# Placing the long products beside even key tiles and the units of weighted sums one and three to a tile, in an attention and mixture-of-experts layer

## The diff under test

GpSimd's quarter moves from odd tiles (without 31) to even tiles (without 0). In the blocks, long pieces go beside even tiles and light ones beside odd tiles, and the same holds for the FFN jobs of all groups but the last two. Pieces move from chunks 0 and 1 to chunks 2 and 3. The units follow a new table: tile 2 has units in chunks 0 and 1, tile 3 in chunks 2 and 3, every other even tile one in chunk 1, every other odd tile three in chunks 0, 1 and 2. ScalarE takes a piece out of PSUM behind the exponential of its own tile number, formerly one tile earlier in its program, and the first layer norm's statistics move to tile 28 of the block before.

```diff
-SHARED = [tile % 2 == 1 and tile < TILES - 1 for tile in range(TILES)]
+SHARED = [tile % 2 == 0 and tile > 0 for tile in range(TILES)]
...
-PRE_AT = {6: "h1T", 7: "Q", 8: "K", 9: "V"}
-POST_AT = {4: "Wo", 11: "h2T", 14: "logits", 19: "prefix"}
+PRE_AT = {5: "h1T", 6: "Q", 8: "K", 10: "V"}
+POST_AT = {4: "Wo", 11: "h2T", 13: "logits", 19: "prefix"}
...
+STATS_AT = {0: 1, **{TILES * (n - 2) + 28: n for n in range(2, BLOCKS)}}
...
-    def take_tile(t):
-        while not is_free(t):
+    def take_tile(t, kind, spread):
+        while not is_free(t) or (spread and (t % 2 == 1) != (kind in LIGHT)):
             t += 1
         return t
...
+        spread = g < NG - 2
+        turned = at["xT", jobs[0]] = take_tile(tile, "xT", spread)
+        tile = turned + 1
         for j in jobs:
...
+            at["U", j] = take_tile(max(tile, turned + 1), "U", spread)
+            tile = at["U", j] + 1
+            if j + 1 in jobs:
+                turned = at["xT", j + 1] = take_tile(tile, "xT", spread)
+                if not spread:
+                    tile = turned + 1
+            at["Y", j] = take_tile(tile, "Y", spread)
+            tile = at["Y", j] + 1
...
+def unit_slots():
+    slots = {}
+    units = [(T, e) for T in range(NT) for e in range(2)]
+    done = 0
+    for T in range(TILES * BLOCKS + 3):
+        b, tile = divmod(T, TILES)
+        if T < 3:
+            continue
+        chunks = {2: (0, 1), 3: (2, 3)}.get(tile, (1,) if tile % 2 == 0 else (0, 1, 2))
+        for ch in chunks:
+            slots[T, ch] = units[done]
+            done += 1
+    assert done == 2 * NT
+    return slots
+
+UNITS = unit_slots()
...
-                    if T in PIECES and ch < 2:
-                        piece(*PIECES[T], ch)
-                    if 3 <= T < NT + 3:
-                        if tile == 3:
...
-                        elif tile == 4 and ch == 0:
...
-                            weighted(T - 4, 0)
-                            weighted(T - 4, 1)
-                        elif ch == 2:
-                            weighted(T - 3, 0)
-                        elif ch == 3:
-                            weighted(T - 3, 1)
-                    if tile == 2 and ch == 3 and 1 <= b <= BLOCKS:
+                    if (T, ch) in UNITS:
+                        of, e = UNITS[T, ch]
+                        if of % TILES == 0 and e == 0 and of > 0:
+                            pe.wait_ge(r_taken, of // TILES)
+                        weighted(of, e)
+                    if T in PIECES and ch >= 2:
+                        piece(*PIECES[T], ch - 2)
+                    if tile == 2 and ch == 1 and 1 <= b <= BLOCKS:
                         add_pool_sum(b - 1)
...
-                if T + 1 in PIECES and PIECES[T + 1][0] in BY_ACT:
-                    take(*PIECES[T + 1])
+                if T in PIECES and PIECES[T][0] in BY_ACT:
+                    take(*PIECES[T])
...
-                    if pre and at == (0, 1):
-                        dve.wait_ge(x_in, 16 * (i + 2))
-                        layer_stats("one", xin, i + 1)
-                    if ch == 1 and T in PIECES and PIECES[T][0] == "Y":
+                    if ch == 1 and T in STATS_AT:
+                        n = STATS_AT[T]
+                        dve.wait_ge(x_in, 16 * (n + 1))
+                        layer_stats("one", xin, n)
+                    if ch == 3 and T in PIECES and PIECES[T][0] == "Y":
                         take_y(PIECES[T][1])
...
-                    if post and at == (3, 0):
+                    if post and at == (2, 2):
                         weigh_values(b)
...
-                if pre and t == 1:
-                    inverse_deviation("one", i + 1)
-                if pre and t == 3:
-                    normalise("one", xin, xin, rows_of_batch(c1a_r, i + 1), rows_of_batch(sa_r, i + 1), i + 1)
+                if T - 1 in STATS_AT:
+                    inverse_deviation("one", STATS_AT[T - 1])
+                if T - 2 in STATS_AT:
+                    n = STATS_AT[T - 2]
+                    normalise("one", xin, xin, rows_of_batch(c1a_r, n), rows_of_batch(sa_r, n), n)
```

More of the change, by code:

```diff
@@ L57 @@
 ZERO_PARTS = 4
-PRE_AT = {6: "h1T", 7: "Q", 8: "K", 9: "V"}
-POST_AT = {4: "Wo", 11: "h2T", 14: "logits", 19: "prefix"}
+PRE_AT = {5: "h1T", 6: "Q", 8: "K", 10: "V"}
+POST_AT = {4: "Wo", 11: "h2T", 13: "logits", 19: "prefix"}
 PRE_PIECES = ("h1T", "Q", "K", "V")
 LIGHT = ("h1T", "h2T", "logits", "prefix", "xT")
+assert all((t % 2 == 1) == (kind in LIGHT) for at in (PRE_AT, POST_AT) for t, kind in at.items())
 BY_ACT = ("h1T", "Q", "K", "V", "h2T", "xT", "U")
 TABLE_READY = 26
+STATS_AT = {0: 1, **{TILES * (n - 2) + 28: n for n in range(2, BLOCKS)}}
 TAIL_BANKS = 3
@@ L715, in _ @@
                         scores(T, ch)
-                    if T in PIECES and ch < 2:
-                        piece(*PIECES[T], ch)
-                    if 3 <= T < NT + 3:
-                        if tile == 3:
-                            pass
-                        elif tile == 4 and ch == 0:
-                            if b > 0:
-                                pe.wait_ge(r_taken, b)
-                            weighted(T - 4, 0)
-                            weighted(T - 4, 1)
-                        elif ch == 2:
-                            weighted(T - 3, 0)
-                        elif ch == 3:
-                            weighted(T - 3, 1)
-                    if tile == 2 and ch == 3 and 1 <= b <= BLOCKS:
+                    if (T, ch) in UNITS:
[6 more added lines that the diff above has]
+                    if tile == 2 and ch == 1 and 1 <= b <= BLOCKS:
                         add_pool_sum(b - 1)
@@ L992, in _ @@
                         reduce_row(T - 1)
-                    if pre and at == (0, 1):
-                        dve.wait_ge(x_in, 16 * (i + 2))
-                        layer_stats("one", xin, i + 1)
-                    if ch == 1 and T in PIECES and PIECES[T][0] == "Y":
+                    if ch == 1 and T in STATS_AT:
[3 more added lines that the diff above has]
+                    if ch == 3 and T in PIECES and PIECES[T][0] == "Y":
                         take_y(PIECES[T][1])
-                    if post and at == (19, 1):
+                    if post and at == (19, 3):
                         take_prefix(b)
-                    if post and at == (3, 0):
+                    if post and at == (2, 2):
                         weigh_values(b)
-                    if post and at == (4, 1):
+                    if post and at == (4, 3):
                         residual(b)
-                    if post and at == (4, 3):
+                    if post and at == (5, 1):
                         wait_taken(dve, "Wo", b)
                         layer_stats("two", x1, b)
+                    if post and at == (13, 3):
+                        logits(b)
                     if post and at == (14, 0):
-                        logits(b)
-                    if post and at == (14, 1):
                         compare(b)
```

## What the kernel has to compute

```python
# x: (2, 4096, 256), cut into blocks of 256 rows x 16 heads = 4096 positions
h = layernorm(x) * (1 + ca) + sa
Q, K, V = h @ Wq + bq, h @ Wk + bk, h @ Wv + bv      # 16 heads of 16
scores = einsum('neax,nebx->neab', Q * scale, K)     # the reshape mixes rows and heads:
A = softmax(scores, axis=2)                          # each "head" is one block of 4096 positions
x = x + ga * ((A summed against V) @ Wo + bo)        # einsum('neab,neax->neax', A, V)
h = layernorm(x) * (1 + cb) + sb
x = x + gb * ffn(h)     # 8 experts 256 -> 512 -> 256 (relu), best 2 per row, residual, layernorm
```

## The kernel as it stood

| What | Value |
|---|---|
| Time, median of 3 runs | 5778.49 us (5777.81 to 5781.7) |
| Profiled execution, own time | 5775.78 us |
| Its span | 5774.0 us |
| Granted TensorE clock, mean | 0.961 of full speed |
| TensorE busy | 5047.1 us (87%) |
| VectorE busy | 5068.6 us (88%) |
| ScalarE busy | 4288.5 us (74%) |
| GpSimd busy | 3549.2 us (61%) |
| TensorE idle before the weighted sums (line 684), until the weights of line 1041 | 88.6 us |

### One profiled run, no edit

The page is one execution under the profiler, slowest core; times in us unless marked ns, Lnnn a source line. Parts: engine busy times, 40 slices in busy tenths (PEclk is TensorE's granted clock), DMA queues, the critical chain, the costliest instruction groups (busy, mean ns, idle before and its releaser), DMA issues.

```text
span 5774.0 us, 91809 instructions
## 1 busy us (share of the span) xinstructions
PE 5047.1 (87%) x31496; PEld 1913.2 (33%) x31496; DVE 5068.6 (88%) x10206; ACT 4288.5 (74%) x3386; POOL 3549.2 (61%) x4831
## 2 busy tenths in 40 slices
PE   3888889998899998999899998899889998899954
PEld 1222223442233322333233432343323342233434
DVE  3999999998999999988998989898898899988931
ACT  2888877877777777777777777787777787777831
POOL 1566665656765567555775567665686566765543
PEclk7999999999999999999999999999999999999988
DMA  4343224433344413444324432434334432344236
GB/s 111 93 112 72 32 30 93 91 88 66 77 96 88 102 44 81 104 92 89 54 79 91 106 77 49 95 92 88 73 63 103 90 92 59 81 94 90 84 119 196
DMA packets 500531, 495.98 MB, mean 86 GB/s; under 512 B 38112, under 2 KB 411232, under 8 KB 500064
## 3 DMA queue, kind: packets, MB, share of 16 engines
q1 hardware_dynamic: 487776, 456.54, 35.7%
q0 software_dynamic: 12288, 33.57, 1.8%
HBM read 363.09 MB, written 126.89 MB: 85 GB/s over the span
## 4 chain that ended last, share of the span: by engine, by line
PE 37%; DVE 22%; POOL 15%; issue 13%; DMA 6%; SPq 4%; ACT 3%; POOLq 0%; DVEq 0%; ACTq 0%
DVE E L818 19%; PE R L684 14%; PE S L673 13%; POOL pool_sum L1057 4%; DMA xs<-sorted_dram 4%; PE M L647 3%; PE M L636 2%; SPq L428 2%; ACT E L740 2%; POOL E L1055 2%; PE M L596 2%; POOL rz L1037 2%; POOL yg L1170 1%; POOL x L1096 1%; DMA E<-sorted_dram 1%
## 5 line engine op out<-in xcount | busy, mean ns | idle before, releaser
L818 DVE TENSOR_SCALAR_CACHE_REDUCE E<-S 128x1024 f32<-128x1024 f32 x4096 | 4823.5, 1218 | 448.9 <-PE S L673 432.2
L740 ACT ACTIVATE E<-E,row_min 128x4096 f32<-128x4096 f32 x1024 | 3801.4, 3714 | 626.4 <-DVE row_min L825 626.1
L673 PE MATMUL S<-qT,kT 128*128 128x512 bf16 x8192 | 2416.0, 386 | 274.4 <-DVE E L818 230.8
L684 PE MATMUL R<-E,wsum 128*32 128x512 f32 (+1 forms) x16384 | 2011.3, 565 | 88.6 <-POOL wsum L1041 88.6
L1037 POOL TENSOR_TENSOR rz<-zsum,minus_one 128x1 f32<-128x1 f32 x1024 | 566.3, 553 | 1649.9 <-ACT E L740 1642.9
L673 PEld LDWEIGHTS S<-qT,kT 128*128 128x128 bf16 x8192 | 588.1, 98 | 2243.7 <-DVE E L818 1648.8
L1057 POOL TENSOR_TENSOR pool_sum<-pool_sum,E 128x1024 f32<-128x1024 f32 x448 | 1070.5, 2390 | 37.4
L684 PEld LDWEIGHTS R<-E,wsum 128*32 128x32 f32 x16384 | 328.4, 109 | 989.4 <-issue 801.3
L1055 POOL TENSOR_SCALAR E<-E,rz 128x1024 f32<-128x1024 f32 x448 | 500.8, 1118 | 1.0 <-issue 0.6
L759 ACT ACTIVATE hid<-M,bias_s 128x128 f32<-128x128 f32 x644 | 183.3, 367 | 249.0 <-PE M L636 249.0
L636 PEld LDWEIGHTS M<-xT,w1s 128*128 128x128 f32 x2576 | 337.3, 191 | 47.3 <-ACT hT L746 3.8
(11 more groups left out here) (205 smaller groups left out, 2572.9 us busy)
## 6 DMA issues: line engine op xcount, KB each, us to landing
w1s<-in_L_ffn_W SPq DMA_DIRECT2D x161, 512.0 KB, 3.8
w2s<-in_L_ffn_W SPq DMA_DIRECT2D x161, 512.0 KB, 4.0
sorted_dram<-hid SPq DMA_DIRECT2D x12, 2816.0 KB, 17.9
qT<-q_dram SPq DMA_DIRECT2D x256, 128.0 KB, 9.4
kT<-k_dram SPq DMA_DIRECT2D x256, 128.0 KB, 10.2
E<-in_L_ffn_W SPq DMA_DIRECT2D x46, 512.0 KB, 4.6
bias_s<-bias_dram SPq DMA_DIRECT2D x161, 130.0 KB, 3.6
xs<-sorted_dram SPq DMA_DIRECT2D x161, 128.0 KB, 2.8
```

The costliest lines, as they stand in the source:

```text
L673: last = pe.matmul(S[n % 3][:, h, :], kT[b % 2][:, tile_cols(tile)], qT[b % 2][:, q0:q0 + 512], start=True, stop=True)
L684: last = pe.matmul(R[32 * q:32 * q + 32, h, :], wsum[T % 3][:, DH * (1 - e):DH * (3 - e)], heads[:, q, e, h, :], start=(tile == 0 and e == ...
L740: nc.scalar.activation(E[T % RING][:, :], E[T % RING][:, :], ACT.Exp, bias=row_min[T % 3][:, :], scale=-1.0, accum_out=zsum[T % 3][:, :]). ...
L818: dve.tensor_scalar(E[T % RING][:, ch * CHUNK:(ch + 1) * CHUNK].rearrange("p (h n) -> p h n", h=2), S[n % 3][:, :, :], -1.0, None, ALU.mul ...
```

## Timing with the edit

The kernel now needs 4.3% more time.

The changed kernel takes 6027.49 us (median of 4 runs, 6016.35 to 6036.23) against 5780.09 us before (4 runs): ratio 1.0427, 95% interval 1.0403 to 1.045. It is slower by 247 us; 290 us less had been forecast. The profiled execution took 6016.35 us, its span is 6014.6 us, and the mean granted clock is 0.941.

The account below looks back on a forecast made before the run. VectorE was taken to set the pace wherever TensorE keeps up. From 5778 us, the 432 us of waits for score products less 145 us remaining were subtracted, giving 5491 us; predicted 5490 us, range 5410 to 5610.

Parts of the forecast that it names:

- VectorE's copies, wherever TensorE keeps up: Inside the loop: VectorE sets the pace wherever TensorE keeps up, at 9.76 us per pair of tiles without waits.
- The 432.2 us that VectorE waited for score products: Idle time before the minimum copies that ends with a score product; all but 145 us of it was to come back.
- Without these waits a block takes VectorE 156.1 us: Once-a-block period of 169.6 us less 13.5 us of waits for score products, leaving VectorE 156.1 us a block.
- A tile with a long product costs TensorE 5.27 to 5.70 us against VectorE's 4.88: Tiles with a long product before the change: 5.70 us on TensorE, 5.27 where GpSimd takes its quarter, both exceeding VectorE's 4.88.
- A pair of tiles takes TensorE 9.2 to 9.7 us afterwards: After the change: even tile 4.61 us, odd 4.60; a pair 9.2, about 9.7 with a transpose, against VectorE's 9.76.
- Weights would come late for the earlier units: Earlier unit waits 0.4 us for weights in each of 1024 tiles, spreading gains only 300 us: 5888 us; slower given 0.04.

## Looking back

### Why the prediction was wrong

The forecast was 5490 us, 290 us faster; the kernel took 6027.49 us, 247 us slower. The main cause of the slowdown is that the new placing needs the rows of the FFN's transpose, `xs`, before they can have arrived. They are loaded behind the 16 loads of qT and kT for the next block. TensorE's waits for them rose from 187.8 to 423.1 us, in stalls of mostly 15 to 19 us once a block. With xs loaded early the changed kernel fell to 5755.9 us, and the new placing alone, put into the kernel before, took 6006.6 us.

- *What bounds the kernel: VectorE's copies, wherever TensorE keeps up.* Right. Copies took 1217 to 1219 ns each in every kernel, and nearly all that was lost came as idle time before them.
- *The 432.2 us that VectorE waited for score products are TensorE's excess work beside long products, and 287 of them come back.* This is the step that failed. A row names only the instruction that ended a wait, and the score products were late for other reasons. In the trace before, 175 of the 432 us are waits of 6 to 30 us, 52 us are one wait at the start, 32 us are waits of 2.5 to 6 us, and only 172 us are waits of up to 2.5 us, the kind that an excess of 0.4 to 0.8 us in a tile can make. With xs loaded early and the loads of qT and kT cut from 16 to 2 a block, the same kernel waits 210.6 us; 222 us were delay by the loads and what followed from it. The page before had 187.8 us of TensorE waiting for `xs<-sorted_dram`, a row that the forecast did not use.
- *Without these waits a block takes VectorE 156.1 us.* No run came to it: with the loads cut, the kernel before took 162.2 us a block, with 210.6 us of waits still left in the whole run.
- *A tile with a long product costs TensorE 5.27 to 5.70 us against VectorE's 4.88, and spreading the work removes that.* The durations are read rightly, the gain was not. VectorE's waits of up to 2.5 us fell from 172 us over the run to 130 by the change, and from 126 to 107 in the two kernels with most of the loads cut.
- *A pair of tiles takes TensorE 9.2 to 9.7 us afterwards, so VectorE need not wait.* The sum put the arrival of inputs at nothing. The change moved transposes relative to SyncE's program, which asks for the 16 loads at tile 12: from tile 17 to tile 15, and into six blocks that had no such stall.
- *Weights would come late for the earlier units (the way to a slower kernel, at 5888 us).* The mechanism exists and its size was far off: TensorE's waits for the weights rose by about 60 us and not 410, from 88.0 to 149.2 us in the two kernels with most of the loads cut. It is not what made the kernel slower. Those two differ by 19.5 us, mostly in VectorE's busy time: 5075.6 against 5059.5 us, though the mean copy did not change.

Those 16 us have rows. GpSimd's quarter moved to even tiles, and its 2.4 us additions now run beside VectorE's small two-input instructions of the routing. Three of these, `gt`, `past` and `over`, take 25 us more in all, which slightly cheaper copies offset in part. Two of them in the changed kernel (ns min/median/max):

```profile
L950 DVE TENSOR_TENSOR past<-cum,job_no x8: 350/1388/1410, 838.5 to 5796.6; 128x184 f32<-128x184 f32 x8
L878 DVE TENSOR_TENSOR gt<-lg x32: 278/822/916, 327.6 to 5789.7; 128x128 f32<-128x128 f32 x32
```

The kernel before had

```profile
L925 DVE TENSOR_TENSOR past<-cum,job_no x8: 349/349/351, 846.8 to 5558.0; 128x184 f32<-128x184 f32 x8
L853 DVE TENSOR_TENSOR gt<-lg x32: 284/286/1096, 335.4 to 5551.1; 128x128 f32<-128x128 f32 x32
```

With the new placing alone, and GpSimd's quarter left in odd tiles, they took nearly what they had before, and VectorE was busy 5067.6 us, where it is 5087.1 in the changed kernel:

```profile
L861 DVE TENSOR_TENSOR gt<-lg x32: 280/312/2421, 337.3 to 5792.3; 128x128 f32<-128x128 f32 x32
L933 DVE TENSOR_TENSOR past<-cum,job_no x8: 349/351/352, 847.4 to 5799.2; 128x184 f32<-128x184 f32 x8
```

One of them in the timeline of the changed kernel, beside GpSimd: the addition ends at 839.69, and VectorE's instruction, which takes 0.35 us otherwise, at 839.90.

```profile
837.31 2.38 POOL L1083 TENSOR_TENSOR pool_sum<-pool_sum,E 128x1024 f32<-128x1024 f32 x1
838.52 1.38 DVE L950 TENSOR_TENSOR past<-cum,job_no 128x184 f32<-128x184 f32 x1
```

The Trainium skill, SBUF — State Buffer, section "Who interferes with whom", says that a VectorE instruction with two SBUF inputs contends with a GpSimd instruction that reads SBUF; its section "Summary: rules for kernel authors" adds that the second one to issue fully blocks until the first finishes. The trace agrees with the first: 1388 ns where it was 349. It comes near the second: the instruction ended 0.21 us after the addition did. The quarter was not put back alone in the changed kernel, so it is shown that the placing is not what slows these instructions, and argued that the quarter, and not the order of the units, is.

How the 247 us split is known in part. With the store of the Q and K parts one tile sooner in SyncE's program, ahead of a wait for a product Y and a load of W2, the changed kernel took 5883.8 us, 144 less. With xs loaded early it took 272 us less. With the placing alone, where that store did not have to wait, the kernel before took 226 us more. These overlap and do not add up: each acts on the same stall. In the trace of the changed kernel, xs was issued 4.5 to 7.8 us after TensorE was ready for it and needed another 9.7 to 12.5 us, against a median of 2.8 us from issue to landing over all xs loads before. An issue in time is not enough behind the 16 loads: with xs asked for earlier in the kernel before, it was issued 3.6 us before TensorE was ready in one block, and TensorE still waited 6.2 us.

The Trainium skill, DMA: Bandwidth & Descriptors, section "Queues, rings and completion order", says that descriptors are consumed in ring order on each DMA engine. The trace agrees as far as it can: in the kernel before, xs loads issued within 6 us of the last of the 16 loads landed after 8.8 to 12.3 us, and after 2.5 to 4.6 us where xs was loaded early and 14 of the 16 were left out.

### What to carry to other kernels

A row "waited for engine X" names the messenger: before moving X's work around, follow its own late stretches back, to DMA rows too, and subtract them from what the move can win. When pieces of work move in a software pipeline, list for each moved piece when its input is requested in the program of the engine that issues the transfers, and what stands ahead of it there. Request an input as soon as its buffer is free, and not beside the work that happens to precede its use.

### What the runs showed of the hardware

- A DMA issue on SyncE took 0.32 to 0.56 us (medians by position, in the six kernels with 16 loads) in the first 12 of 16 loads of 128 KB issued in a row, with single ones up to 2.2 us, and 1.1 to 1.3 us in the last four, up to 3.4. What stood behind them in SyncE's program waited for that, too. Why the last four are slow, no run here shows.
- After a stall of 18 us TensorE worked at a granted clock of 0.50 for 4 us (its levels are 1.2 and 2.4 GHz) and at 1.00 thereafter: a unit took 1.78 us and then 1.06. Over the run the mean clock fell from 0.961 to 0.941 and returned to 0.962 when the stalls for xs were taken away.
- 14 loads of 128 KB a block left out, with xs loaded early, took 243 us from the kernel before (5783.0 to 5539.7 us); the early load alone accounts for 51 of them. That is more than the 187.8 us of waits for xs in the trace. The clock rose from 0.961 to 0.977 as well; how much of the rest is the slow TensorE behind each stall was not separated.
- A VectorE instruction of two SBUF inputs, 128x184 in fp32, took 349 ns alone and 1388 ns beside a GpSimd addition of 2.4 us; one of 128x128 took 286 and 822 ns in the median.
